# Third attention: the common terms of some rows added by a product with the identity

## The diff under test

For heads 2, 5, 8, ... 62 (21 of the 64), GpSimd treats only the first three of the four tiles of rows. For the last tile, TensorE adds `C` to the scores in PSUM by a second matmul with the identity, VectorE subtracts the scores from the untouched `M` with a row maximum in place of the minimum, and ScalarE negates that maximum before it applies exp.

```diff
+MULTIPLIED = 3
...
+            def multiplied(i, qt):
+                return not per_group and i >= READY and i % MULTIPLIED == MULTIPLIED - 1 and qt == ST - 1
...
-                            eng.tensor_tensor(M[:, slot], C[:, b % 2], M[:, slot], ALU.subtract).then_inc(s_m, 1)
+                            last = ST - 1 if multiplied(i, ST - 1) else ST
+                            eng.tensor_tensor(M[:, slot, 0:last], C[:, b % 2, 0:last], M[:, slot, 0:last], ALU.subtract).then_inc(s_m, 1)
...
-                        eng.matmul(pS[:, qt % 2, :], of, by, start=True, stop=True).then_inc(s_s, 1)
+                        ins = eng.matmul(pS[:, qt % 2, :], of, by, start=True, stop=not multiplied(i, qt))
+                        if multiplied(i, qt):
+                            b = i // H
+                            eng.wait_ge(s_c[b % 2], 16 * (b // 2 + 1))
+                            ins = eng.matmul(pS[:, qt % 2, :], self.ident[:], C[:, b % 2, qt, :], start=False, stop=True)
+                        ins.then_inc(s_s, 1)
...
+                                if multiplied(i, qt):
+                                    eng.tensor_tensor_reduce(X[:, i % 3, qt, :], M[:, slot, qt, :], pS[:, qt % 2, :], 2.0, LOWEST, ALU.subtract, ALU.max,
+                                                             mx[:, i % 3, qt:qt + 1]).then_inc(s_x, 1)
+                                    continue
...
+                                if multiplied(h, qt):
+                                    eng.activation(nm[:, h % 3, qt:qt + 1], mx[:, h % 3, qt:qt + 1], ACT.Copy, scale=-1.0).then_inc(s_nm, 1)
+                                    eng.wait_ge(s_nm, (h + 1) // MULTIPLIED)
+                                    eng.activation(X[:, h % 3, qt, :], X[:, h % 3, qt, :], ACT.Exp, bias=nm[:, h % 3, qt:qt + 1]).then_inc(s_p, 1)
+                                    continue
```

## The program it belongs to

```python
def _L1_xattn_ref(query, key, value, spatial_bias, directional_bias, key_padding_mask, attn_mask, ...):
    B, T, S, H, D = 4, 512, 512, 16, 16
    ...
    scores = jnp.einsum('bhtd,bhsd->bhts', q, k) * scale
    scores = scores + attn_mask[None, None, :, :]
    scores = jnp.where(pad, -jnp.inf, scores)
    scores = scores + spatial_bias + directional_bias   # both are fside_Bx16xSxS2_0
    probs = jax.nn.softmax(scores, axis=-1)
    out = jnp.einsum('bhts,bhsd->bhtd', probs, v)
```

## The kernel as it stood

| | |
|---|---|
| median of 3 runs | 1699.03 us (1698.71 to 1701.14) |
| the profiled execution's own time | 1700.69 us |
| its span in the profile | 1698.9 us |
| third attention, from GpSimd's first addition | 922 us to about 1213 us |
| TensorE, VectorE busy over the span | 1534.0 us (90%), 1069.2 us (63%) |
| ScalarE, GpSimd busy over the span | 839.8 us (49%), 531.8 us (31%) |

### Its profile

How to read it: one execution, slowest core, us unless ns; L and a number is a source line. 1 busy time by engine, 2 the same in 40 slices (tenths; PEclk the granted TensorE clock), 3 DMA queues, 4 the chain that set the end, 5 groups by cost and what they waited for, 6 DMA issues and landing times. The chain is left out here.

```text
span 1698.9 us, 24413 instructions
## 1 busy us (share of the span) xinstructions
PE 1534.0 (90%) x8304; PEld 1018.9 (60%) x8304; DVE 1069.2 (63%) x2656; ACT 839.8 (49%) x1341; POOL 531.8 (31%) x348
## 2 busy tenths in 40 slices
PE   7899999979999997779956799899879999999996
PEld 4566666565644444479954555555554666677774
DVE  5699999754887867636656888888764451222221
ACT  3688888734566672312206777777632222111110
POOL 0112110004000000401113999999513226132323
PEclk9999999989999999889988999999989999999999
DMA  7443432006443314467736879898332002244441
GB/s 253 161 125 113 130 96 65 27 26 210 99 112 105 98 55 155 156 220 251 255 137 243 313 273 324 272 321 282 122 123 101 1 7 95 81 134 146 140 144 12
DMA packets 135623, 254.17 MB, mean 150 GB/s; under 512 B 29755, under 2 KB 67536, under 8 KB 126160
## 3 DMA queue, kind: packets, MB, share of 16 engines
q1 hardware_dynamic: 124320, 241.24, 43.1%
q0 software_dynamic: 10128, 10.35, 2.3%
q10 hardware_dynamic: 1056, 1.05, 0.2%
HBM read 202.82 MB, written 54.52 MB: 151 GB/s over the span
## 5 line engine op out<-in xcount | busy, mean ns | idle before, releaser
L667 DVE CUSTOM_DVE_ANT_0 X<-pS,M 128x512 f32<-128x512 f32 x512 | 340.6, 690 | 60.0 <-POOL M L594 37.2
L617 PE MATMUL pT<-ident,X 128*128 128x128 f32 x2048 | 305.5, 272 | 2.8 <-ACT PT L705 2.8
L608 PE MATMUL pS<-k,q 65*128 65x512 f32 (+1 forms) x512 | 254.1, 496 | 46.1 <-DVE mx L667 32.8
L594 POOL TENSOR_TENSOR M<-C,M 128x2048 f32<-128x2048 f32 x63 | 286.1, 4582 | 5.9 <-DMA M<-in_fside_Bx16xSxS 5.5
L617 PEld LDWEIGHTS pT<-ident,X 128*128 128x128 f32 x2048 | 253.9, 140 | 42.5 <-ACT X L695 3.8
L468 PE MATMUL pO<-PT,V 128*17 128x512 f32 x1536 | 200.6, 598 | 1.0 <-ACT OT L898 1.0
L608 PEld LDWEIGHTS pS<-k,q 65*128 65x128 f32 (+1 forms) x512 | 97.9, 191 | 164.7 <-DVE mx L667 101.1
L868 DVE TENSOR_REDUCE nm<-pS 128x1 fp32r<-128x512 f32 x256 | 163.7, 685 | 38.8 <-PE pS L808 29.6
L695 ACT ACTIVATE X<-X,nm 128x512 f32<-128x512 f32 x256 | 164.1, 712 | 24.8 <-POOL nm L576 24.6
L695 ACT ACTIVATE X<-X,mx 128x512 f32<-128x512 f32 x256 | 165.1, 716 | 3.8 <-DVE mx L667 3.5
L679 DVE COPY PT<-pT 128x1024 f32<-128x1024 f32 x128 | 156.2, 1220 | 6.7 <-PE pT L617 6.7
(11 more groups left out here) (319 smaller groups left out, 2152.0 us busy)
## 6 DMA issues: line engine op xcount, KB each, us to landing
M<-in_fside_Bx16xSxS SPq DMA_DIRECT2D x64, 1024.0 KB, 7.2
w<-in_L_ffn_ew SPq DMA_DIRECT2D x48, 512.0 KB, 5.5
w<-in_L_ffn_W SPq DMA_DIRECT2D x23, 1024.0 KB, 5.4
q<-q_stacks SPq DMA_DIRECT2D x192, 64.0 KB, 3.6
k<-k_stacks SPq DMA_DIRECT2D x128, 64.0 KB, 3.0
k_stacks<-hi SPq DMA_DIRECT2D x24, 256.0 KB, 2.4
q_stacks<-hi SPq DMA_DIRECT2D x24, 256.0 KB, 2.1
q_stacks<-lo SPq DMA_DIRECT2D x24, 256.0 KB, 2.1
```

Of the source, the lines that this page charges most:

```text
L594: eng.tensor_tensor(M[:, slot], C[:, b % 2], M[:, slot], ALU.subtract).then_inc(s_m, 1)
L608: eng.matmul(pS[:, qt % 2, :], of, by, start=True, stop=True).then_inc(s_s, 1)
L617: ins = eng.transpose(pT[:, kt, qt * P:(qt + 1) * P], X[:, t % 3, qt, kt * P:(kt + 1) * P], self.ident[:])
L667: eng.tensor_tensor_reduce(X[:, i % 3, qt, :], pS[:, qt % 2, :], M[:, slot, qt, :], 2.0 if not per_group else 1.0, HIGHEST if not per_grou ...
```

## Expected

GpSimd was taken to bound the third attention, then TensorE: 257 us plus 19 us of products is 276 us against about 288, 12 us less. It took 13 us and predicted 1,686 us, between 1,677 and 1,696 us.

## Measured

About level: a run takes 0.19% less time than it did.

The changed kernel takes 1697.66 us (median of 20 runs, 1693.37 to 1700.95) against 1700.12 us for the kernel before on the same chips: a ratio of 0.9981, 95% interval [0.9973, 0.9989], about 3 us faster where 13 us were forecast.

The account below looks back on a forecast made before the run.

Parts of the forecast that it names:

- GpSimd's saving: Third attention: a quarter less of every third addition saves 1.15 us for each of 21 heads, 24 us in all.
- The product's price: Third attention, TensorE: an fp32 product of 512 columns costs about 0.9 us, 19 us for 21 heads.
- The bound moves to TensorE: Third attention: 63 heads take 257 us at the first attention's pace, 276 us with products, against about 288 before.
- GpSimd as the bound of the kernel before: Third attention, 922 to 1,213 us: GpSimd's 63 additions keep it busy 286.1 of 291 us and set the pace.
- The strongest case named against the forecast: Third attention: product delays VectorE and ScalarE, M's loads hold GpSimd; 19 us added, perhaps 15 saved, 1,703 us; slower 0.07.

## Looking back

### Why the prediction was wrong

The forecast was 1,686 us; the kernel took 1697.66 us against 1700.12 us before.

**The main cause: the loads.** The stage has to load `M` (1 MB a head), queries and keys, and these loads allowed hardly a faster pace than GpSimd. When GpSimd was relieved of 21 us, its waits for `M` grew by about as much, from 5.5 to 26.1 us, and the attention (VectorE's first to last eviction of the stage, in one trace of each kernel) went from 288.3 to 286.7 us. Four runs show it. With half of `M`'s bytes in each load the changed attention took 276.8 us. With the product left out but the loads whole it took 286.3 us. With the loads of `M` issued ahead of those of queries and keys, or by another engine, the waits moved to the keys (28.2 and 37.4 us of TensorE's weight loads) and the kernel took 1699.21 and 1706.99 us, no less than with the change alone.

**GpSimd's saving: right.** A quarter less was forecast to save 1.15 us for each of 21 heads, 24 us; it measured 4,579 - 3,487 = 1,092 ns, 23 us (its busy time, in which neighbouring records overlap, fell by 21.2 us, from 286.1 to 264.9). The Trainium skill's "GPSIMD Engine Reference", section "Elementwise — side-by-side cycle accounting", has 4,497 ns for an addition of 2,048 fp32 elements; here the whole addition took 4,579 ns, which agrees within 2%.

**The product's price: right.** About 0.9 us each, 19 us, was forecast from a product of another shape. TensorE's two instructions for one product took 1.02 us together in the timeline, and VectorE waited 19.6 us for the 21 products, 0.93 us each. TensorE's own waits for VectorE took up part of it, as forecast (29.5 to 15.2 us), but VectorE waited for each of the products.

**The bound moves to TensorE, at the first attention's pace plus the product, 276 us: the step that failed.** The number was right for TensorE: with half of `M`'s bytes the changed attention took 276.8 us, with TensorE busy 98% of the time, as in the first attention. But it was taken as the next limit, from the kernel's first attention, the same loop over 64 heads, which loads no `M` for each head. Stretches of the kernel before (us, then busy us and count of PE, PEld, DVE, ACT and POOL, granted clock, DMA engines' busy share, GB/s), inside the first attention and inside the third:

```profile
80.00:330.00 250.00, 245.73 (x1739) 163.52 (x1738) 237.13 (x573) 217.23 (x320) 36.18 (x90) 1.00 0.33 96
```

```profile
940.00:1200.00 260.00, 233.87 (x1601) 150.18 (x1602) 219.53 (x530) 200.85 (x293) 254.42 (x58) 1.00 0.86 298
```

The DMA engines were 33% busy at 96 GB/s in the stage whose pace was borrowed, and 86% busy at 298 GB/s in the stage to which it was applied. What GpSimd adds was not the only difference between the two. In the changed kernel the same stretch shows 86% and 300 GB/s, and with half of `M`'s bytes 62% and 187 GB/s:

```profile
940.00:1200.00 260.00, 246.50 (x1648) 158.03 (x1649) 220.52 (x533) 204.16 (x312) 236.28 (x57) 1.00 0.86 300
```

```profile
940.00:1200.00 260.00, 254.87 (x1715) 163.65 (x1714) 228.78 (x551) 211.09 (x324) 244.22 (x59) 1.00 0.62 187
```

**GpSimd as the bound of the kernel before: right, but over-sized.** The 288 us were put down to GpSimd alone. With half the bytes in the old kernel they became 282.7 us, GpSimd back to back, so 5.6 us were already the loads'. Of the 11.5 us forecast for the attention (288.3 to 276.8), 5.9 us were GpSimd's to give (282.7 to 276.8; by the medians with half the bytes 3.5 us, 1692.71 to 1689.25), and at full size the loads let through 1.6.

**The strongest case named against the forecast, 1,703 us,** was that the product holds up VectorE while `M`'s loads keep GpSimd from running ahead: 19 us added, 15 saved. The mechanism was present in both parts, 19.6 us of waits for the product against 23.1 us fewer for GpSimd (37.2 to 14.1), and it ended just on the faster side. But the product was not what cost most: without it VectorE waited 31.4 us for GpSimd instead, the attention was 0.4 us shorter, and the median 3.0 us lower (1694.68 us), of more than 10 us that were missing. Under the loads' pace the product was nearly free. With `M`'s loads issued ahead of the others, leaving it out lowered the median by 4.9 us (1699.21 to 1694.29).

**Left open.** Whether the loads bind by the DMA engines' throughput or by the turn of a slot of `M`: from VectorE's last read of it over the issue, the landing and GpSimd's addition to VectorE's next read, four heads later. Half the bytes shorten both. The trace of the changed kernel speaks for a share of the second. The slot followed there was read out at 1114.52 us, its load was issued at 1119.01 us behind ten others, GpSimd started on it at 1126.46 us and VectorE at 1131.04 us: 16.5 us, and VectorE needs 2.7 us more to read it, where four heads at TensorE's 4.39 us (276.8 us for 63) are 17.6 us. It is one of the longer turns (GpSimd's 2.62 us of waiting there is the second longest of 21). A fifth slot for `M`, which would tell the two apart, was not tried.

### What to carry to other kernels

Before taking work off the engine that bounds a stage, list every other stream's pace in that same stage, the loads among them. Here, as the attention's length over 63 heads, GpSimd alone allowed 4.49 us a head (282.7 us, old kernel with half of `M`'s bytes; its first additions run ahead of the first eviction, so this is less than the 4.58 us of one addition), the loads 4.48 to 4.54 (282.4 and 286.3 us, changed kernel without the product, with `M`'s loads first and in the old order), and only then came TensorE with 4.39 (276.8 us). A pace borrowed from a sister stage holds only where it moves the same bytes; compare the DMA share of the two stretches first. And a relieved engine that starts to wait for its loads has handed the bound to them: issuing them earlier gave the old kernel 3.8 us of its attention, but in the changed one it only moved the wait to the other loads on the same DMA engines, and nothing but fewer bytes brought the stage to TensorE's pace.

### What the runs showed of the hardware

- Loads held the stage at a mean busy share of the DMA engines of 86% and 300 GB/s; whether by throughput or by the turn of `M`'s four slots is open.
- Half the bytes did not halve a load's time: `M`'s landing went from 7.1 to 5.2 us at the median. The 64 KB key loads of the same kernel, with their bytes unchanged, landed after 2.1 us instead of 3.2.
- A second issuing engine made the stage longer: with `M`'s loads on ScalarE the whole time was 1.0027 of the kernel before, against 0.9981 with all loads on SyncE. `M` landed sooner (6.1 us, not 7.1) and the 64 KB key loads later (4.7, not 3.2).
